# Blank products at the start, moved weight loads, a new order of some steps, and attention transposes that read 100 of 128 partitions

**Profiler page.** How to read it: one execution, slowest core, us unless ns; L and a number is a source line. 1 busy time by engine, 2 the same in 40 slices (tenths; PEclk the granted TensorE clock), 3 DMA queues, 4 the chain that set the end, 5 groups by cost and what they waited for, 6 DMA issues and landing times.

```text
span 285.3 us, 5740 instructions
## 1 busy us (share of the span) xinstructions
PE 249.1 (87%) x2336; PEld 176.7 (62%) x2336; DVE 149.5 (52%) x328; ACT 97.7 (34%) x215; POOL 43.2 (15%) x65
## 2 busy tenths in 40 slices
PE   3999878999999997979997799889988999999840
PEld 2776757777778765976656678668752443443630
DVE  0147837956595476465498665766532111122065
ACT  1152743444300866712547362114211223322100
POOL 8000000010001044541000000320700111111201
PEclk9999969999999999997999999999999999999996
DMA  7945990000000000029400000896251010000132
GB/s 236 367 193 222 420 439 29 2 5 0 2 0 0 0 2 0 0 52 415 198 2 2 2 3 2 320 352 141 61 138 35 0 39 18 21 18 18 39 83 83
DMA packets 10346, 28.25 MB, mean 99 GB/s; under 512 B 2065, under 2 KB 7697, under 8 KB 8657
## 3 DMA queue, kind: packets, MB, share of 16 engines
q1 hardware_dynamic: 8640, 24.87, 24.0%
q0 software_dynamic: 672, 1.64, 1.8%
q10 hardware_dynamic: 1008, 1.38, 1.4%
HBM read 24.60 MB, written 3.28 MB: 98 GB/s over the span
## 4 chain that ended last, share of the span: by engine, by line
PE 70%; DVE 13%; ACT 8%; issue 5%; POOL 1%; DMA 1%; POOLq 0%; DVEq 0%
PE ps L1598 10%; PE ps L1336 7%; PE ps L1363 6%; PE ps L1192 6%; PE ps L1621 4%; PE ps L1165 4%; PE ps L1251 4%; PE ps L1528 4%; PE ps L1521 3%; PE ps L1268 3%; PE ps L1442 2%; PE ps L1220 2%; ACT late L559 2%; PE ps L1239 2%; PE ps L1611 2%
## 5 line engine op out<-in xcount | busy, mean ns | idle before, releaser
L1598 PE MATMUL ps<-ex,soft 128*64 x64 | 30.4, 599 | 1.3 <-ACT soft L703 1.3
L1600 PE MATMUL ps<-ex,soft 128*64 128x512 f32 x64 | 30.4, 599 | 0.0
L1122 DVE SCALAR_TENSOR_TENSOR big<-big,ps 128x512 f32<-128x512 f32 x8 | 5.5, 686 | 36.4 <-ACT big L710 36.4
L1251 PE MATMUL ps<-cst,soft 128*128 128x128 f32 x128 | 18.4, 288 | 1.6 <-ACT soft L551 0.8
L1268 PE MATMUL ps<-ex,late 128*64 128x34 f32 x512 | 17.0, 226 | 2.4 <-issue 1.4
L1165 PE MATMUL ps<-ex 128*128 128x288 f32 x48 | 14.9, 478 | 4.5 <-DMA ex<-in_patches 4.5
L1268 PEld LDWEIGHTS ps<-ex,late 128*64 128x64 f32 x512 | 16.0, 139 | 4.1 <-issue 2.4
L559 ACT ACTIVATE late<-ps 128x288 f32<-128x288 f32 x32 | 13.1, 410 | 13.5 <-PE ps L1251 13.0
L1251 PEld LDWEIGHTS ps<-cst,soft 128*128 128x128 f32 x128 | 14.4, 145 | 4.7 <-ACT late L559 2.4
L1363 PE MATMUL ps<-oT,ex 128*128 128x288 f32 x64 | 16.2, 409 | 0.9 <-ACT oT L564 0.5
L1521 PE MATMUL ps<-hT,sh 128*128 128x288 f32 x64 | 16.4, 409 | 0.2 <-DVE big L1022 0.2
(11 more groups left out here) (196 smaller groups left out, 500.3 us busy)
## 6 DMA issues: line engine op xcount, KB each, us to landing
ex<-in_experts SPq DMA_DIRECT2D x8, 1536.0 KB, 11.7
ex<-in_patches SPq DMA_DIRECT2D x6, 288.0 KB, 6.0
sh<-in_shared SPq DMA_DIRECT2D x1, 1536.0 KB, 12.5
slot_in<-late SPq DMA_DIRECT2D x8, 128.5 KB, 14.4
soft<-slot_in SPq DMA_DIRECT2D x8, 128.5 KB, 2.6
ex<-in_w_proj SPq DMA_DIRECT2D x1, 1024.0 KB, 7.0
w_sb<-in_w SPq DMA_DIRECT2D x1, 1024.0 KB, 8.9
ex<-in_w SPq DMA_DIRECT2D x1, 1024.0 KB, 4.8
```

Source lines behind the costliest of these rows:

```text
L1251: last = tr(into[:, j * P:(j + 1) * P], soft[:, n % 2, 2 * t:2 * t + 2, :].rearrange("p a b -> p (a b)"), ident)
L1598: mm(into[0:PART, :], xsT[:, s % 2, k, 0:PART], ex[:, bass.ds(expert[s] * EW + begin, INNER)], start=(k == 0), stop=(k == DC - 1))
L1600: last = mm(into[PART:SLOT, :], xsT[:, s % 2, k, PART:SLOT], ex[:, s * EW + begin:s * EW + begin + INNER], start=(k == 0), stop=(k == DC - 1))
```

**Old kernel.**

- time, median of 3 executions: 289.69 us (287.89 to 292.19)
- the profiled execution's own time: 287.07 us
- its span: 285.3 us
- TensorE busy: 249.1 us (87%)
- VectorE, ScalarE, GpSimd busy: 149.5, 97.7, 43.2 us
- chain that ended last: TensorE, VectorE, ScalarE: 70%, 13%, 8%
- embedding, first 28 matmul records: start at 4.45 us, 9.80 us long
- one embedding record, median and longest: 406 ns, 820 ns
- granted clock 38-40, 40-42, 42-44 us: 0.50, 0.50, 0.50
- granted clock 126-128, 128-130, 130-132, 132-134 us: 1.00, 0.88, 0.50, 0.76
- TensorE busy, 126-128 us: 0.58 of 2.00 us
- DMA share 28-35, 35-42, 42-50, 50-60 us: 1.04, 0.99, 0.18, 0.01
- the 1 MB loads, issue to landing: 4.8 to 8.9 us
- layer 0: last `values`, first `down`: end at 62.5 us, start at 75.97 us

**Computes.**

```python
h = tok(x)                                   # 16 images x 36 patches, 256 wide
h = layernorm(h + attn0(h))                  # 16 heads, 4 key heads; then h@W1.T, silu, @W2.T
h = layernorm(h + ffn0(h))                   # ternary weights + low rank, relu squared
h = layernorm(h + attn1(h))                  # 16 heads, qkv, output projection
h = layernorm(h + moe(h))                    # layernorm, top-1 of 8 experts, shared expert

def _bitlinear(x, w_latent):
    scale = clip(mean(abs(w_latent), axis=1), 1e-05)
    tern = clip(round(w_latent / scale), -1.0, 1.0)
    return x @ (tern * scale).T              # value of the straight-through form

def ffn0(x):
    h = _bitlinear(x, w_fc) + gate * (x @ v.T @ fast_b.T @ u.T)
    r = maximum(h, 0.0)
    return _bitlinear(r * r, w_proj)
```

**Change tried.** A bfloat16 tile of zeros is set by VectorE, and TensorE multiplies it eight times (512 columns each) into a bank before the embedding. `fc_nat` lies in `sh`, and `w1_sb` where `fcT` is written later; both are loaded without a wait. `w2`, `w_proj`, `qkv1`, `w_out` and experts 0 and 1 are loaded after the last `values` of layer 0, the shared expert after the transposes of `w_fc`. In layer 1 the second half's `back` goes ahead of the first value products; the low-rank part of half 1 comes one step earlier on TensorE and three and one earlier on ScalarE, and TensorE no longer waits for its low part ahead of `down_part(0, 0)`; VectorE takes the moments of `norm(1, 0)` ahead of the last `square_low`, and GpSimd its root ahead of two memsets. The transposes of `weights` and `heads` read 100 partitions and write 100 columns of each 128.

```diff
--- before.py
+++ after.py
@@ -48,6 +48,7 @@
 VSIZE = 2 * (IMAGES // 2) * 16 * (HD + 1)
 VAT = 2 * EW - VSIZE
 ROW = D + 1
+ROWS = 64 + SEQ
 GATE0, UP0, DOWN0 = 0, DC * INNER, 2 * DC * INNER
 
 
@@ -95,14 +96,14 @@
         pat_sb = under(6, 0, PC, TOK)
         wp_sb = under(6, PC * TOK, PC, D)
         qkv0_sb = under(6, PC * (TOK + D), DC, 2 * D + KVW)
-        w1_sb = under(6, 0, DC, HID)
-        fc_nat = under(6, DC * HID, HC, D)
+        fc_nat = sh[:, 0:HC * D].rearrange("p (a b) -> p a b", a=HC)
 
 
         def rounded_at(name, base, at, shape):
             return nc.alloc_sbuf_tensor_at(name, [P] + shape, F32R, offset=base + 4 * at)
 
 
+        w1_sb = nc.alloc_sbuf_tensor_at("w1_sb", [P, DC, HID], F32, offset=next_place())
         fcT = sb("fcT", [P, DC, HID], F32R)
         w2_sb = nc.alloc_sbuf_tensor_at("w2_sb", [P, HC, D], F32, offset=next_place())
         projT = sb("projT", [P, HC, D], F32R)
@@ -120,6 +121,7 @@
         mid = big[:, 0:HC * TOK].rearrange("p (a b) -> p a b", a=HC)
         qT = big[:, 0:DC * PAD].rearrange("p (a b) -> p a b", a=DC)
         mask_bf = nc.alloc_sbuf_tensor_at("mask_bf", [P, P + SEQ], BF16, offset=next_place() + 4 * 3744)
+        blank = nc.alloc_sbuf_tensor_at("blank", [P, 512], BF16, offset=next_place() + 4 * 3840)
         late = sb("late", [P, 4096])
         osb = late[:, 1536:2560].rearrange("p (n r d) -> p n r d", n=2, r=2)
         qk0_sb = late[:, 1536:1536 + 3 * D].rearrange("p (k n) -> p k n", k=DC)
@@ -267,6 +269,7 @@
         v_ones = sem("v_ones")
         p_pad = sem("p_pad")
         mask_ready = sem("mask_ready")
+        blank_zero = sem("blank_zero")
 
         sh_act = sem("sh_act")
         route_done = sem("route_done")
@@ -377,15 +380,18 @@
             for dst, src in ((u_sb[:], u), (v_sb[:], v), (fb_sb[:], fast_b),
                              (gate_sb[:], gate), (lnw[:], ln_w), (lnb[:], ln_b), (router_sb[:], router)):
                 sp.dma_start(dst, src).then_inc(L["small"], 16)
+            sp.dma_start(fc_nat, w_fc).then_inc(L["fc"], 16)
+            sp.dma_start(w1_sb[:], w1).then_inc(L["w1"], 16)
+            sp.wait_ge(o_done, SETS)
+            sp.dma_start(w2_sb[:], w2).then_inc(L["w2"], 16)
             sp.dma_start(proj_nat, w_proj).then_inc(L["proj"], 16)
-            sp.dma_start(w2_sb[:], w2).then_inc(L["w2"], 16)
-            sp.wait_ge(embedded, 4)
-            sp.dma_start(w1_sb, w1).then_inc(L["w1"], 16)
-            sp.dma_start(fc_nat, w_fc).then_inc(L["fc"], 16)
             sp.dma_start(qkv1_sb[:], qkv1).then_inc(L["qkv1"], 16)
             sp.dma_start(wo_sb[:], w_out).then_inc(L["wo"], 16)
-            sp.dma_start(sh[:], shared).then_inc(L["shared"], 16)
-            for e in (0, 1, 2, 6, 7, 3, 4, 5):
+            for e in (0, 1, None, 2, 6, 7, 3, 4, 5):
+                if e is None:
+                    sp.wait_ge(tern_done, 4)
+                    sp.dma_start(sh[:], shared).then_inc(L["shared"], 16)
+                    continue
                 if e == 2:
                     sp.wait_ge(down_done, 8)
                 if e == 3:
@@ -453,6 +459,7 @@
                     pool.wait_ge(mid_ready, 2 * HC + i - 3)
                 nc.gpsimd.tensor_tensor(squares[:, i % 4, :], relus[:, i % 4, :], relus[:, i % 4, :],
                                         ALU.mult).then_inc(sq_ready, 1)
+            rsqrt(2)
             pool.wait_ge(up_done, 4 * HC)
             pool.wait_ge(mid_ready, 4 * HC)
             nc.gpsimd.memset(vflat[:, 0:512], 0.0).then_inc(v_again, 1)
@@ -460,8 +467,7 @@
             for hh in range(2):
                 nc.gpsimd.memset(v17[64 * hh:64 * hh + 64, 0, 0:2, hh:16:2, HD:HD + 1], 1.0).then_inc(v_ones, 1)
                 pool.wait_ge(v_ones, hh + 3)
-            for n in range(2, 4):
-                rsqrt(n)
+            rsqrt(3)
             pool.wait_ge(down_done, 8)
             nc.gpsimd.memset(qT[:, :, TOK:PAD], 0.0).then_inc(pads_zero, 1)
 
@@ -668,9 +674,9 @@
                 act.wait_ge(relu_ready, i + 1)
                 nc.scalar.activation(r_hi[:, i % HC, cols(i // HC)], relus[:, i % 4, :],
                                      ACT.Square).then_inc(hi_ready, 1)
+                if i == 2:
+                    low_rank(1)
                 if i == 5:
-                    low_rank(1)
-                if i == 6:
                     high_part(1)
             attention(1)
             heads_out(2 * SETS - 1)
@@ -746,6 +752,7 @@
                     ps[:, 4 + 2 * H + m, 0:HALF].rearrange("p (b t) -> p b t", t=SEQ), pbias[:, m:m + 1],
                     pos_sb[:, m, :].unsqueeze(1).to_broadcast([P, 8, SEQ]), ALU.add, ALU.add).then_inc(h_ready, 1)
 
+            V.memset(blank[:], 0.0).then_inc(blank_zero, 1)
             dve.wait_ge(L["bias"], 32)
             embedding(0, 0)
             embedding(0, 1)
@@ -917,15 +924,21 @@
             def rows_of(n, H, t):
                 return ps[0:TILE, model(n, H) + t // 2, (t % 2) * D:(t % 2) * D + D]
 
-            def norm(n, H):
+            def norm_start(n, H):
                 dve.wait_ge(tm_done, 2 * n + H + 1)
                 if n:
                     dve.wait_ge(fm_done, 4 * (n - 1) + 2 * H + 2)
                 moments(lambda t: rows_of(n, H, t), 2 * n + H)
+
+            def norm_end(n, H):
                 dve.wait_ge(rstd_ready, 2 * n + H + 1)
                 for t in range(TH):
                     last = normalize(tm[0:TILE, TH * H + t, :], rows_of(n, H, t), t)
                 last.then_inc(tm_ready, 1)
+
+            def norm(n, H):
+                norm_start(n, H)
+                norm_end(n, H)
 
             def moments_twice(H):
 
@@ -1007,8 +1020,10 @@
                     t_low(1)
                 if i == HC + 5:
                     residual(1, 0, lambda m: proj_scale[:, m:m + 1])
+                if i == 2 * HC - 1:
+                    norm_start(1, 0)
                 square_low(i)
-            norm(1, 0)
+            norm_end(1, 0)
             residual(1, 1, lambda m: proj_scale[:, m:m + 1])
             feature_major(1, 0)
             norm(1, 1)
@@ -1167,6 +1182,13 @@
                 if k == PC - 1:
                     last.then_inc(embedded, 1)
 
+            def keep_warm(n, into):
+
+                for j in range(n):
+                    mm(bank(into), blank[:, 0:P], blank[:], start=True, stop=True)
+
+            pe.wait_ge(blank_zero, 1)
+            keep_warm(8, 0)
             for k in range(PC):
                 for m in range(DC):
                     embed(0, m, k)
@@ -1248,8 +1270,9 @@
                     pe.wait_ge(s_exp, 2 * n + 1 + r // 2)
                     for j in range(4):
                         t = 4 * r + j
-                        last = tr(into[:, j * P:(j + 1) * P],
-                                  soft[:, n % 2, 2 * t:2 * t + 2, :].rearrange("p a b -> p (a b)"), ident)
+                        last = tr(into[:, j * P:j * P + ROWS],
+                                  soft[0:ROWS, n % 2, 2 * t:2 * t + 2, :].rearrange("p a b -> p (a b)"),
+                                  ident[0:ROWS, 0:ROWS])
                     last.then_inc(ring_full, 1)
 
             def values(n):
@@ -1276,19 +1299,19 @@
                 for r in range(2):
                     for c in range(DC):
                         at = c * 2 * P + r * P
-                        last = tr(into[:, at:at + P], osb[:, n % 2, r, c * P:(c + 1) * P], ident)
+                        last = tr(into[:, at:at + ROWS], osb[0:ROWS, n % 2, r, c * P:(c + 1) * P],
+                                  ident[0:ROWS, 0:ROWS])
                 last.then_inc(ring_full, 1)
 
             def attention(layer, w, stage, between, before_last, in_last=None):
                 n0 = SETS * layer
                 projections(layer, 0, w, stage)
+                if layer == 0:
+                    grouped_values(qkv0_sb, 0)
+                between()
                 if layer:
                     set_values(0)
                     set_values(1)
-                else:
-                    grouped_values(qkv0_sb, 0)
-                between()
-                if layer:
                     projections(1, 1, w, stage)
                     set_values(2)
                     pe.wait_ge(raw_out, raw_at(4))
@@ -1471,11 +1494,10 @@
             for i in range(4, HC):
                 fc_part(i)
                 u_part(i)
-                if i == 5:
+                if i == 4:
                     low_rank(1)
                 if i == 6:
                     mixed(1)
-            pe.wait_ge(t_lo_ready, 4)
             down_part(0, 0)
             down_part(0, 1)
             for i in range(HC, 2 * HC):
```

**Effect.** New time over old: 0.9612, so faster.

The changed kernel took 278.77 us, the median of 4 executions (276.46 to 280.07), against 289.49 us for the kernel before (287.89 to 292.19, 4 executions): a ratio of 0.9612, 95% interval 0.951 to 0.9714. The profiled execution took 277.79 us, with a span of 276.0 us. The ratios in this document leave out executions in a slower state of the chip; the medians are of all.

What follows compares the result with a forecast made beforehand. Where the change acts, it took the kernel as a serial TensorE program with short holes, not bound by bandwidth; 2.0 + 1.5 + 1.5 + 1.4 + 0.7 + 0.7 = 7.8 us off 289.7 gave 281.9 us, in 277.5 to 286.5.

Steps and rivals of the forecast that it cites:

- The start: Embedding at half pace until about 10 us: blank products start that period some four microseconds earlier, gaining about 2.0 us.
- The low-rank part: Its earlier place removes TensorE's 1.5 us wait behind ScalarE, and perhaps some of the 0.6 us behind VectorE.
- The moments: Taken earlier, they remove TensorE's 1.4 us wait before the transposes back.
- The value products in the wait for the second projections: Value products fill TensorE's 0.7 us wait before layer 1's second projections, gaining 0.7 us.
- The clock: Clock of 0.50 at 130 to 132 us, behind a shrinking hole: 0.7 us gained; the 38 to 44 us stretch stays.
- The transposes: 100 columns save about 24 ns in each of 160 transposes, 3.8 us; shared with the two-bank round trip, 1.5 us.
- The loads: Moved loads cost nothing: w2 leaves near 62 us and lands in 5 to 9 us, before its need at 76 us.
- The strongest way to the other side: w2 shares DMA engines, TensorE stands about 4 us before the down products, clock falls: about 294 us; slower 0.04.

**Why the prediction came near, and where its terms were off.**

The main cause of the measured outcome, 289.49 to 278.77 us, is the new order of four steps around ffn0 and the start of layer 1. With these orders put back in the changed kernel it took 288.29 us, 9.5 of the 10.7 us; alone in the kernel before they brought 5.0 us (283.60 us). Holes of TensorE that closed are 4.3 us of that in the traces. Time at half clock (a granted clock of 0.50, 1.2 GHz) makes up most of the rest: between executions with about the same time at half clock the changed kernel and the one with the orders put back differ by 5.4 to 5.7 us. The rest of the gain is the blank products (1 to 2 us) and the shorter transposes (some 2 us at like time at half clock, nothing in the medians).

In the two profiled executions, 9.3 us apart, the gain by stage is 2.1 us up to the first projection, 1.2 from there to ffn0's first low-rank product, 2.6 in ffn0, 1.0 in the hole behind it, 2.6 up to the first scores of layer 1 and 1.1 in its attention, less 1.3 us behind it. The medians differ by 10.7 us; the profiled execution of the kernel before, 287.07 us, was faster than all four that its median is taken from.

The prediction gave 281.9 us, in 277.5 to 286.5; its direction and range held, and the gain was 10.7 for 7.8 us. That the sum came near is in part luck: the low-rank part and the clock near 130 us were counted too low, each by 1 us or more, and the transposes, counted at 1.5 us, brought nothing in the medians. Point by point:

- **The start, 2.0 us for the blank products.** Held: the first projection came 2.1 us earlier (14.09 to 12.00 us), and the slow products of the start ended at 5.7 us for 10.1. Without the blank products in the changed kernel it came 1.0 us later, and the executions at like half clock were 1.1 and 2.2 us slower, so the term is 1 to 2 us. The Trainium skill, "TensorE: Matmul & The Clock Gate", section "What's actually happening", says that this is run-variable, with 6, 11 or 14 slow products at the start of one and the same kernel. These traces agree as far as kernels with one and the same start can show it: in the five profiles with blank products the slow products ended between 3.9 and 6.4 us. In the kernel before they ended at 10 us and in the changed one without the blank products at 8 us, though the embedding's first product began within 0.1 us of the same time.
- **The low-rank part, 1.5 us.** Mis-sized. The prediction took the wait behind ScalarE and left the 0.6 us behind VectorE as a perhaps. Put back alone, this part made ffn0's first down product 2.5 us later: both waits, and more. On top the clock fell to 0.50 right behind the two holes, another 1.6 us in the profile, and the kernel took 283.69 us, 4.9 more.
- **The moments, 1.4 us.** A little too much: the hole before the transposes back shrank from 1.42 to 0.42 us. What is left is still a wait for VectorE's normalized rows, which come that much behind the last down product.
- **The value products in the wait for the second projections, 0.7 us.** Held: the wait is gone from the trace.
- **The clock, 0.7 us, and a half-clock stretch in layer 0 that stays.** Near 130 us more than that came: from the transposes back behind ffn0 to the first scores of layer 1 the trace has 16.11 for 18.70 us, 2.6 us, of which 0.7 is the wait of the point above, and 1.9 are left for the clock, which no longer falls there. But the prediction treated half clock as two fixed places with one price, and over the whole kernel the clock gave nothing back. Up to the last product the profiled executions had 13.7 us at half clock for 10.2 before: layer 0's stretch grew from 6.8 to 10.2 us, and a new fall at 186.6 us goes with the 1.3 us lost behind layer 1's attention. Executions of one kernel differ by it, too: the changed kernel had 14.3 to 27.8 us at half clock and took 276.46 to 280.07 us, the one with the orders put back 28.4 to 45.0 us and 285.47 to 290.29.
- **The transposes, 1.5 us.** Failed in the result. With all 128 rows read again the kernel took 277.59 us, no more than the changed 278.77. The mechanism was right in the trace: 1.1 us in layer 1 and 0.4 in the early part of layer 0, and 2.0 to 2.2 us between executions at like half clock. But with the shorter transposes TensorE spent 14.3 to 27.8 us at half clock, with the long ones 8.8 to 14.9. That is what four executions each show, and of 14 executions with short transposes and the new orders only three had under 15 us. That the one brings the other, by TensorE's lower activity in the attention, is argued, not shown.
- **The loads, neutral.** Held by the traces: at the old times the kernel took 279.44 us, 0.7 more than the changed one, and 277.65 against 277.79 in two executions with the same time at half clock, whose steps come within 0.15 us of each other.
- **The strongest way to the other side.** It did not come: w2 left at 59.4 us, and the down products began at 72.50 us without a wait for it.

Why are the orders worth 9.5 us within the change and 5.0 alone? At like time at half clock they are not so far apart: 5.4 to 5.7 us within the change, and alone 282.63 us at 14.6 us of it against 287.36 to 288.46 at 16.0 for the kernel before, which is 4.7 to 5.8 less. What differs is the time at half clock. With all parts of the change but the orders a kernel spends 28 to 45 us there, the kernel before 16 to 25 in 13 executions (and 28.5 in three on another chip, which took 292.6 to 293.2 us); so blank products, moved loads and short transposes without the orders gained time and lost it again, 288.29 for 288.63 us. Why they bring that time is open: no run separates which of the three does it. Nor were the moments and the earlier transposes back put back by themselves; together their share is what the low-rank part leaves, 9.5 less 4.9 us.

**What to carry to other kernels.**

Look for short waits of TensorE in a dense stage and for the step of another engine that ends them. Here moving such a step up, by one place on TensorE and by three and one on ScalarE, was worth 4.9 us: its two holes made a delay of 2.5 us, and the rest was the clock that fell behind them. Less work on TensorE is no gain by itself where the path turns on ScalarE's copies and the clock: judge such a change by executions at like time at half clock, and by the whole. Where one kernel's executions scatter by over 1%, set the time of each against its mean granted clock before any part is given a price. And before a busy total is read as "holes closed", take out the work that only fills a hole, such as the blank products here.

**What the runs showed of the hardware.**

- The granted clock took two levels, 1.00 and 0.50, 2.4 and 1.2 GHz; other figures in two-microsecond rows are means over a change. The Trainium skill, "TensorE: Matmul & The Clock Gate", section "What's actually happening", calls the setting binary, and these traces agree. Within one kernel time grew with the time at 0.50 by about 0.3 us a microsecond (changed kernel: 276.46 us at 14.3, 280.07 us at 27.8, so 3.61 over 13.5; with the old loads 275.33 us at 10.9 and 284.86 at 38.5).
- At the start the row says 1.00 while the products run at half pace: in the kernel before four records touch each microsecond from 6 to 10 us and six from 10 on, all in rows that say 1.00. The trace's first clock record begins only at 10.07 us there, and at 5.68 us in the changed kernel, where its products speed up; for the time ahead of that record the 1.00 is no measurement, and the records of the products are what tells the pace.
- TensorE can stand, in the midst of a run of equal products, with no wait that the trace shows. It did so where the weight loads were on their way or had just landed: for 0.54 us at 34.2 us and 0.85 us at 44.7 us in the kernel before, for 0.54 and 3.72 us (34.0 and 42.2 us) in the profile of the orders alone, and for 0.84 us at 31.6 us when the old loads were put back into the changed kernel. In the five profiles whose loads come later the value products have no such hole. So the holes go with the loads; by what way is open. In the longest a 16 KB packet of the instruction queue stands in the DMA records, from 43.4 to 44.4 us, but no such packet lies in the other four.
